# Attention A: relative-position rows of 2,112 columns, written in two 64-row halves with a shift of their own

## The diff under test

W falls from 2,176 to 2,112. A tile's 128 rows become two halves of 64, on partitions 0 to 63 and 64 to 127; each half has its own `edge` and its own first position column. A matmul of 128 query rows becomes two of 64 query rows, each over the same number of columns, and the tail becomes two matmuls of 64 columns. The write of `rel` keeps its form, with rows of W floats. The read of `z` has three dimensions in HBM: two halves SH * W apart, 64 rows with a pitch of W - 1, 2,048 columns.

```diff
@@ -40,7 +40,8 @@
 PARTS = 3
 SLOTS = 6
 KROWS = SLOTS * HD
-W = S + P
+SH = P // 2
+W = S + SH
 PAD = 16
 FLAT = S * W
 RING = 4
@@ -188,7 +189,7 @@
         rg = pb("rg", [P, 3, CH])
         op = pb("op", [P, CH])
         po = op[:, 0:P]
-        tail = op[:, 2 * P:3 * P]
+        tail = op[:, 2 * P:2 * P + SH]
         on = op[:, P:P + OB * VW].rearrange("p (o w) -> p o w", o=OB)
         scf = sc[:, :, :].rearrange("p b c -> p (b c)")
 
@@ -558,26 +559,32 @@
                 if c == R_FIRST and n % NT == 0:
                     hd = n // NT
                     e.wait_ge(qv_loaded[hd % NB], base.pairs + (hd // NB + 1) * QK_INC)
-                hd, i0 = n // NT % NB, n % NT * P
-                edge = min(max(i0 + P - c * CH, 0), CH)
-                if edge > 0:
-                    j0 = PAD + S - P - i0 + c * CH
-                    mm = e.matmul(rg[:, R_BANK[c], 0:edge], qv_s[hd][:, i0:i0 + P], pos_b[hd][:, j0:j0 + edge],
-                                  start=True, stop=True)
-                if edge < CH:
-                    j0 = PAD + c * CH + edge - i0 - P - 1
-                    mm = e.matmul(rg[:, R_BANK[c], edge:CH], qv_s[hd][:, i0 + 1:i0 + P + 1],
-                                  pos_b[hd][:, j0:j0 + CH - edge], start=True, stop=True)
+                hd = n // NT % NB
+                blocks = [(g, n % NT * P + g * SH) for g in range(P // SH)]
+                edges = [min(max(i0 + SH - c * CH, 0), CH) for _, i0 in blocks]
+                for (g, i0), edge in zip(blocks, edges):
+                    if edge > 0:
+                        j0 = PAD + S - SH - i0 + c * CH
+                        mm = e.matmul(rg[g * SH:(g + 1) * SH, R_BANK[c], 0:edge], qv_s[hd][:, i0:i0 + SH],
+                                      pos_b[hd][:, j0:j0 + edge], start=True, stop=True)
+                for (g, i0), edge in zip(blocks, edges):
+                    if edge < CH:
+                        j0 = PAD + c * CH + edge - i0 - SH - 1
+                        mm = e.matmul(rg[g * SH:(g + 1) * SH, R_BANK[c], edge:CH], qv_s[hd][:, i0 + 1:i0 + SH + 1],
+                                      pos_b[hd][:, j0:j0 + CH - edge], start=True, stop=True)
                 mm.then_inc(r_full[c], 1)
 
             def row_tail(base, n, first):
 
-                hd, i0 = n // NT % NB, n % NT * P
+                hd = n // NT % NB
                 if not first:
                     e.wait_ge(tail_copied, base.tiles + n)
-                j0, m = PAD + S - i0 - P - 1, min(P, S - i0 - 1)
-                e.matmul(tail[0:m, :], qv_s[hd][:, i0 + 1:i0 + 1 + m], pos_b[hd][:, j0:j0 + P],
-                         start=True, stop=True).then_inc(tail_full, 1)
+                for g in range(P // SH):
+                    i0 = n % NT * P + g * SH
+                    j0, m = PAD + S - i0 - SH - 1, min(SH, S - i0 - 1)
+                    mm = e.matmul(tail[g * SH:g * SH + m, :], qv_s[hd][:, i0 + 1:i0 + 1 + m],
+                                  pos_b[hd][:, j0:j0 + SH], start=True, stop=True)
+                mm.then_inc(tail_full, 1)
 
             def content(p, base, n, half, first):
 
@@ -818,7 +825,8 @@
             def read_rows(n):
 
                 k, hd, i0 = n % RING, n // NT % NB, n % NT * P
-                shifted = bass.AP(tensor=rel_d.tensor, offset=hd * FLAT + i0 * W + P - 1, ap=[[W - 1, P], [1, S]])
+                shifted = bass.AP(tensor=rel_d.tensor, offset=hd * FLAT + i0 * W + SH - 1,
+                                  ap=[[SH * W, P // SH], [W - 1, SH], [1, S]])
                 e.dma_start(z[:, k, :], shifted).then_inc(rel_in[k], 16)
 
             def write_rows(base, n):
```

## The program it belongs to

```python
def _relative_shift(x):
    b, h, s, _ = x.shape
    x = jnp.pad(x, ((0, 0), (0, 0), (0, 0), (1, 0)))
    x = x.reshape(b, h, s + 1, s)
    return x[:, :, 1:, :].reshape(b, h, s, s)
...
content_score = jnp.einsum('bhsp,bhtp->bhst', q + u, k)
pos_score = jnp.einsum('bhsp,htp->bhst', q + v, pos)
pos_score = _relative_shift(pos_score)
score = (content_score + pos_score) / jnp.sqrt(jnp.float32(P))
weights = jax.nn.softmax(score, axis=-1)
out = jnp.einsum('bhst,bhtp->bhsp', weights, val)
```

## Where the time went without the edit

| | |
|---|---|
| measured time, median of 3 runs | 10149.34 us |
| profiled execution, own time | 10140.79 us |
| profiled execution, span | 10139.0 us |
| mean granted TensorE clock, share of full | 0.953 |
| TensorE busy (PE) | 8886.4 us, 88% |
| weight loads (PEld) | 5859.4 us, 58% |
| VectorE (DVE) | 5898.7 us, 58% |
| ScalarE (ACT) | 5848.5 us, 58% |
| GpSimd (POOL) | 2784.1 us, 27% |
| bytes moved by DMA | 2543.52 MB, mean 251 GB/s |

### One profiled run, no edit

One profiled execution on the slowest core, in us unless ns is written; L12 is line 12 of the kernel. 1 busy time (PEld: TensorE's weight loads), 2 busy tenths in 40 slices (PEclk: granted clock), 3 DMA queues, 4 the chain that ended last, 5 costly groups with the idle time before them and its releaser, 6 DMA issues. The chain is left out here.

```text
span 10139.0 us, 255314 instructions
## 1 busy us (share of the span) xinstructions
PE 8886.4 (88%) x91488; PEld 5859.4 (58%) x91488; DVE 5898.7 (58%) x12492; ACT 5848.5 (58%) x10813; POOL 2784.1 (27%) x2894
## 2 busy tenths in 40 slices
PE   5888989899698898989968889898996888889899
PEld 3666666445466666645546666664554666666445
DVE  3666664564466666467446666646734666664673
ACT  4766764454466676445447667644544666664453
POOL 2333332100233333210023333321013333332101
PEclk8999999899899999989979999998998999999899
DMA  6999994110699999321069999932107999992110
GB/s 249 405 394 393 406 394 175 67 36 15 238 400 391 386 407 399 157 71 32 15 256 407 395 395 405 394 126 71 36 13 284 399 394 392 404 397 110 67 36 23
DMA packets 430659, 2543.52 MB, mean 251 GB/s; under 512 B 58752, under 2 KB 80768, under 8 KB 166912
## 3 DMA queue, kind: packets, MB, share of 16 engines
q1 hardware_dynamic: 429312, 2526.01, 63.4%
HBM read 1276.14 MB, written 1248.85 MB: 249 GB/s over the span
## 5 line engine op out<-in xcount | busy, mean ns | idle before, releaser
L778 POOL TENSOR_SCALAR z<-z,nmax 128x1024 f32<-128x1024 f32 x2048 | 2275.5, 1123 | 3772.4 <-DVE nmax L727 3772.4
L717 DVE CUSTOM_DVE_ANT_0 z<-sc,z 128x1024 f32<-128x1024 f32 x2048 | 2496.6, 1220 | 1376.2 <-DMA z<-rel_rows 1076.6
L690 ACT ACTIVATE pT<-rg 128x512 f32<-128x512 f32 x4096 | 2448.3, 598 | 724.1 <-PE rg L598 662.7
L598 PE MATMUL rg<-ident,z 128*128 128x128 f32 x16384 | 2527.5, 277 | 59.1 <-issue 52.0
L598 PEld LDWEIGHTS rg<-ident,z 128*128 128x128 f32 x16384 | 1979.9, 142 | 747.4 <-ACT rel L698 294.6
L698 ACT ACTIVATE rel<-rg 128x512 f32<-128x512 f32 x3072 | 1721.2, 596 | 1170.1 <-PE rg L565 631.4
L1015 ACT ACTIVATE pT<-rg 128x512 f32<-128x512 f32 (+3 forms) x2560 | 1226.2, 530 | 830.0 <-PE rg L947 501.3
L565 PE MATMUL rg<-pos_s,qv_s 96*128 96x512 bf16 (+3 forms) x2560 | 904.7, 359 | 613.0 <-DVE rel L752 608.9
L1031 DVE TENSOR_REDUCE mx_b<-sc 128x1 f32<-128x1024 f32 (+7 forms) x1024 | 1004.7, 991 | 501.9 <-PE sc L929 262.7
L619 PE MATMUL op<-pT,xnT 128*32 128x128 f32 x32768 | 1126.0, 279 | 0.0
L619 PEld LDWEIGHTS op<-pT,xnT 128*32 128x32 f32 x32768 | 844.6, 110 | 244.0 <-issue 151.3
(11 more groups left out here) (111 smaller groups left out, 9066.9 us busy)
## 6 DMA issues: line engine op xcount, KB each, us to landing
rel_rows<-rel SPq DMA_DIRECT2D x1024, 1088.0 KB, 8.8
z<-rel_rows SPq DMA_DIRECT2D x1024, 1024.0 KB, 9.3
v_heads<-rel SPq DMA_DIRECT2D x8, 4096.0 KB, 12.5
xnT<-v_heads SPq DMA_DIRECT2D x128, 256.0 KB, 3.3
qu_parts<-z SPq DMA_DIRECT2D x36, 512.0 KB
qv_parts<-z SPq DMA_DIRECT2D x24, 512.0 KB
k_parts<-z SPq DMA_DIRECT2D x24, 512.0 KB
k_parts<-pT SPq DMA_DIRECT2D x24, 512.0 KB
```

Source lines behind the costliest of these rows:

```text
L598: mm = e.transpose(rg[:, T_BANK[q], (j - 4 * q) * P:(j - 4 * q + 1) * P], z[:, n % RING, j * P:(j + 1) * P], ident[:, :])
L690: e.activation(pT[:, t % 2, q * CH:(q + 1) * CH], rg[:, T_BANK[q], :], ACT.Exp, scale=SCALE).then_inc(p_ready[q], 1)
L717: e.tensor_tensor_reduce(out=zs, in0=scf[:, 2 * half * CH:2 * (half + 1) * CH], in1=zs, scale=1.0, scalar=-3.0e38, op0=ALU.add, op1=ALU.ma ...
L778: e.tensor_scalar(zs, zs, 1.0, nmax[:, n % 2:n % 2 + 1], ALU.mult, ALU.add).then_inc(AA[done], 1)
```

## Measured

The kernel now needs 171.9% more time.

The kernel after takes 27591.32 us (median of 4 runs, 27586.54 to 27593.18) against 10149.73 us before: 2.7192 times as long, 95% interval 2.7161 to 2.7223. Its profiled execution spans 27587.7 us.

A forecast was written before the change was run, and what follows sets the result against it. The prediction took attention A to be bound by the DMA engines. Shorter written rows were to save 84 us, less a little, with the added TensorE work hidden in slack: 10,072 us, range 10,040 to 10,165 us.

The forecast's parts named there:

- the cost of the read: Read of `z` in attention A: a tile reads as much as before, rows per transfer unchanged, queue rate 0.398 MB per us.
- The saved bytes: Writes of attention A: 32,768 bytes less a tile, 33.6 MB over 1,024 tiles, worth 84 us, all on the path.
- milder rival: Written rows: packet time ignores bytes, the saving vanishes, time stays near 10,149 us; chance of within 0.2% was 0.15.
- The halves overlap: TensorE, attention A: two 64-row matmuls per chunk expected to overlap, leaving some 0.1 to 0.3 us a tile for extra loads.
- the strongest rival: TensorE halves don't overlap, adding 0.94 us a tile; time near 10,290 us; chance of slower by over 0.2% was 0.15.
- The slack that was to take it: TensorE's wait on VectorE in attention A, 0.80 us a tile, expected to hold the halves' extra loads.
- bound by the DMA engines: Attention A: DMA queue 99.7% busy from 600 to 1500 us, 5.73 us a tile; VectorE and TensorE only follow.

## Afterwards

### Why the prediction was wrong

It forecast 10,072 us, with a range up to 10,165, and the kernel takes 27,591.

**The main cause: the read of `z` ran on two of the 16 DMA engines.** The step that failed is the cost of the read. The prediction took it that the change reads as much as before, in as many rows, and so at the same rate; it named no way in which the read itself would change. Bytes and rows are the same, and a read packet takes 312 ns where it took 309. But the new HBM pattern has a dimension of two halves outermost, and with it only two read packets are under way at a time. 64 rows on each of two engines at 0.312 us, and 8 rows of the write at 0.327, are 22.6 us a tile; the trace shows 22.7 instead of 5.73, and over 1,024 tiles this makes the 17.4 ms. It was isolated both ways. The kernel before, with nothing changed but that pattern (a second half kept apart by one element), takes 27,675 us. The changed kernel, with nothing changed but the read, which is one flat pattern of 128 rows again (rows 64 to 127 then get wrong columns, but as many bytes), takes 10,220 us; with the read issued as two transfers of 64 rows it takes 11,241 us. With 16 groups outermost the kernel before takes 11,059 us, so it isn't the third dimension as such that costs 17 ms, but the size of the outer one.

The Trainium skill, page "DMA: Bandwidth & Descriptors", section "Why a DMA increments its semaphore by 16 and not by 1", has this rule: a transfer uses the largest number of engines, up to 16, that divides the slowest dimension (other than 1) of both patterns. The traces agree, with 22.6 us worked out from two engines against 22.7 measured.

**The saved bytes were not worth 84 us.** The prediction had 32,768 bytes less a tile, all on the path, for a gain of 84 us. The shorter rows are real: a write packet of 8,448 bytes takes 319 ns, one of 8,704 took 328 (medians), which also rules out the prediction's milder rival, that the shorter row costs as much as the longer one. But with the one flat read of all 128 rows, and everything else of the change kept, the kernel takes 10,219.83 us, 0.75% more than before (0.58 to 0.92%), not 0.8% less. TensorE had become the limit, as the next step says. The read packets also last 352 ns on average there instead of 340; whether that would have used up the saving by itself, no run shows.

**The halves overlap, but cost 0.53 us a tile, not 0.1 to 0.3.** A pair takes 0.41 us, a whole matmul took 0.38; so the strongest rival, halves one after the other, doesn't hold (two matmuls of 512 columns in a row take 0.60). What was left out is what follows a pair: before, the next operation's weights loaded under the row's stream, and the transposes began 0.22 us after it; after a pair they begin 0.34 us after. With the flat read TensorE's busy time per tile goes from 5.13 to 5.66 us, in a tile that lasts 5.77. The slack that was to take it, 125.1 / 157 = 0.80 us, was read too high, from the weight loads. By the matmuls themselves TensorE waited 88.2 / 157 = 0.56 us in the kernel before (600 to 1500 us):

```profile
PE rg L565 <- DVE rel L752: 88.2, 148, 2.4
...
DVE z L717 <- PE sc L591: 46.3, 40, 7.7
```

The 0.53 us nearly fill that. With the flat read TensorE was busy 883 of 900 us and waited 10.7 us for VectorE instead of 88.2, and VectorE's wait changed sides, from the read (158.5 to 42.5 us) to TensorE's content scores (46.3 to 140.1). So the prediction's "bound by the DMA engines" held for the kernel before only by a narrow margin: a second limit stood about 0.56 us a tile behind.

The Trainium skill, page "TensorEngine Tiling (Array Packing)", section "Key Properties", says that changing the tiling mode drains TensorE. The waits fit that: weight loads held up by nothing else that the profile shows wait 192.5 us in 900 with the flat read, mostly in stretches of some 0.2 us, against 69.5 before. That the drain is what these 0.2 us are was not tested by itself.

**Not in the changed kernel, but in the runs that took it apart: a split read costs a tenth.** The kernel before with two reads of 64 rows takes 11,169 us, some 10% more, and with 16 groups of 8 rows 11,059 us. The DMA engines stay 99% busy, but read packets last 435 to 440 ns on average instead of 340, and longer the more of them are in flight (with 15 or 16 of them 569 ns in the run with 16 groups, 356 in the kernel before). Dealing the HBM rows round among the groups changes little (11,016 us, 430 ns), so the order in HBM isn't the cause as far as these two orders tell. The Trainium skill, page "DMA: Bandwidth & Descriptors", section "The descriptor swizzle", says that a transfer of 128 partitions is dealt so that each engine writes one port of SBUF. The packets of the flat read of 128 rows last 340 to 352 ns, those of groups of 8 neighbouring partitions 430 to 435. That the engines meet at the ports fits these runs; no run showed a port.

### What to carry to other kernels

Before changing the form of a large transfer, look at the outermost dimension of both its patterns: here a leading dimension of 2 left 14 of 16 engines without a part in the read. Splitting the transfer in two gave that back but still cost a tenth; only the flat transfer of 128 rows kept its packets near 340 ns. A byte count says nothing on either; the number of packets in flight and the mean time of a packet do. And a queue that is 99% busy isn't proof of the only limit: with the flat read in the changed kernel it showed 99.1% as well, at 348 MB in 900 us, while TensorE set the pace. A saving on such a queue is worth at most the distance to the next limit.

### What was not expected of the hardware

- A pattern with an outer dimension of 2 moved 98 to 99 GB/s in all, where the flat one moved 400. The writes landed after 40.9 us instead of 8.8: of the 128 packets of one write, 112 started within 2.4 us of one another, and the last 16 some 35 us later, behind the reads.
- Issuing a read that isn't the flat 128 rows takes the SyncE queue longer, too: 0.56 us in the median for 16 groups, 0.58 to 0.59 for each one of 64 rows, 0.32 for the flat one (600 to 1500 us).
- The clock granted to TensorE was about 0.65 of full in the stretches where each tile waited some 16 us for its read. The first pair of halves after such a wait ran at 0.50 (1.2 GHz) and took 0.64 us; one 6.4 us later ran at 1.00 (2.4 GHz) and took 0.41.
